# A two-layer attention and expert kernel: splits and scatters spread over the latent attention's steps, background loads cut into pieces

**Profile.** How to read it: one execution, slowest core, us unless ns; L and a number is a source line. 1 busy time by engine, 2 the same in 40 slices (tenths; PEclk the granted TensorE clock), 3 DMA queues, 4 the chain that set the end, 5 groups by cost and what they waited for, 6 DMA issues and landing times. The chain is left out here.

```text
span 683.9 us, 13187 instructions
## 1 busy us (share of the span) xinstructions
PE 584.8 (86%) x3766; PEld 521.3 (76%) x3766; DVE 494.0 (72%) x1613; ACT 399.6 (58%) x1112; POOL 415.3 (61%) x373
## 2 busy tenths in 40 slices
PE   2777899998898989789799897889948998889896
PEld 2655798897787988578688786678836897789886
DVE  5668788787776877596456555987754755899996
ACT  2622656666665666675446454532233963899995
POOL 0305967878878684064666677546265886775753
PEclk9658999999999999899999999999969999999999
DMA  9234434233221124444855862101009990033000
GB/s 293 75 129 128 130 111 128 77 114 85 83 74 32 40 72 153 143 123 144 270 176 161 314 206 61 47 24 38 16 1 280 124 167 0 2 47 64 17 17 17
DMA packets 45878, 71.56 MB, mean 105 GB/s; under 512 B 4336, under 2 KB 34928, under 8 KB 45296
## 3 DMA queue, kind: packets, MB, share of 16 engines
q1 hardware_dynamic: 44272, 66.53, 34.0%
q0 software_dynamic: 1536, 4.20, 1.9%
HBM read 51.04 MB, written 15.47 MB: 97 GB/s over the span
## 5 line engine op out<-in xcount | busy, mean ns | idle before, releaser
L1341 POOL TENSOR_TENSOR rw2l<-raw,rw2h 128x1024 fp32r<-128x1024 f32 x23 | 57.3, 2493 | 65.5 <-ACT rw2h L1258 65.5
L1902 POOL TENSOR_TENSOR pn<-ex,rs 128x384 f32<-128x384 f32 x64 | 52.8, 827 | 37.4 <-DVE rs L1837 37.3
L887 POOL TENSOR_TENSOR pn<-sm,rs 128x384 f32<-128x384 f32 x64 | 53.0, 828 | 31.2 <-DVE rs L729 16.1
L817 ACT CAST cxh<-c_ps 128x256 fp32r<-128x256 f32 x64 | 23.8, 372 | 59.3 <-PE c_ps L681 59.2
L897 POOL TENSOR_TENSOR qt<-qt,bt 64x512 f32<-64x512 f32 x32 | 40.9, 1279 | 17.1 <-DMA bt<-st 11.0
L1258 ACT CAST rw2h<-raw 128x1024 fp32r<-128x1024 f32 x23 | 24.1, 1047 | 35.0 <-PE rd_ps L186 29.4
L904 POOL TENSOR_TENSOR ql<-qt,qh 128x512 fp32r<-128x512 f32 x32 | 41.3, 1290 | 4.7 <-ACT qh L845 2.4
L670 PE MATMUL t_ps<-ident,pn 128*128 128x128 f32 x192 | 32.3, 277 | 11.1 <-POOL pn L887 9.2
L1787 ACT ACTIVATE ex<-sm,nm 128x256 f32<-128x256 f32 x64 | 33.1, 516 | 13.0 <-DVE nm L1832 12.7
L184 PE MATMUL o_ps<-wvh,cxh 128*128 128x256 f32 x128 | 39.9, 312 | 0.6 <-DVE XR L736 0.4
L1725 PE MATMUL t_ps<-ident,pn 128*128 128x128 f32 x192 | 32.8, 280 | 8.6 <-DVE ptl L1842 8.0
(11 more groups left out here) (334 smaller groups left out, 2482.9 us busy)
## 6 DMA issues: line engine op xcount, KB each, us to landing
raw<-in_w SPq DMA_DIRECT2D x23, 512.0 KB, 3.9
raw<-in_w SPq DMA_DIRECT2D x8, 1024.0 KB, 5.2
pk<-in_pairs SPq DMA_DIRECT2D x8, 832.0 KB, 4.5
bt<-st SPq DMA_DIRECT2D x64, 64.0 KB, 2.0
qs<-heads SPq DMA_DIRECT2D x6, 512.0 KB, 16.8
kz<-heads SPq DMA_DIRECT2D x24, 128.0 KB, 10.6
expert_rows<-zero SPq DMA_DIRECT2D x1, 2944.0 KB, 15.6
xg<-expert_rows SPq DMA_DIRECT2D x23, 128.0 KB, 3.4
```

The source lines that it names most:

```text
L887: nc.gpsimd.tensor_mul(pn[u % 2][:].rearrange("p (i c) -> p i c", c=P), ex[u % NS][:].rearrange("p (i c) -> p i c", c=P), rs[u % NS][:].un ...
L1341: nc.gpsimd.tensor_sub(w2l[i % 3][:], raw2[i % 3][:], w2h[i % 2][:]).then_inc(w2_lo, 1)
L1902: nc.gpsimd.tensor_mul(pn[u % 3][:].rearrange("p (i c) -> p i c", c=P), ex[u % 4][:, 0:LIVE].rearrange("p (i c) -> p i c", c=P), rs[u % 4] ...
```

**Old kernel.**

| what | us |
|---|---|
| median of 3 executions | 681.67 (680.43 to 687.34) |
| the profiled execution, its time | 685.73 |
| the profiled execution, its span | 683.9 |
| busy: PE, PE's weight loads | 584.8, 521.3 |
| busy: DVE, ACT, POOL | 494.0, 399.6, 415.3 |

**Reference program.**

```python
# tokens: 4 x 256, width 256; layer 0 has MLA attention (16 heads, batches of 256) and experts, both on xn
xn = _layernorm(x)
x = x + _L0_attn_ref(xn, ...) + _L0_ffn_ref(xn, ...)
xn = _layernorm(x)
x = x + _L1_attn_ref(xn, ...) + _L1_ffn_ref(xn, ...)

# _L0_attn_ref, after the low-rank projections and the rotary embedding
scores = jnp.einsum('bhqd,bhkd->bhqk', query, key_s) * SCALE
scores = jnp.where(causal[None, None], scores, -jnp.inf)
probs = jax.nn.softmax(scores, axis=-1)
attn = jnp.einsum('bhqk,bhkd->bhqd', probs, v)
return attn.transpose(0, 2, 1, 3).reshape(B, S, H * VD) @ o_w.T

# _L0_ffn_ref: 8 experts, two per token, and one shared expert of width 1024
top_logits, top_indices = jax.lax.top_k(x @ router_w, 2)
scores = jax.nn.softmax(top_logits, axis=-1)
for e in range(8):
    g, u = jnp.split(permuted * mask @ w1[e], 2, axis=-1)
    out = out + jnp.where(mask, (jax.nn.silu(g) * u) @ w2[e], 0.0)
shared = jax.nn.silu(x @ w_gate) * (x @ w_up) @ w_down
```

**Modification.** In `latent_attention` the four splits of 128x1024 of the up-projections (ACT, then POOL) become sixteen of a quarter, eight at every fourth step from 24 to 52 and eight at the last steps of the pipeline (58 to 65), with POOL two steps behind ACT. The sixteen scatters, issued two or three together at one step of eight, are issued one at a time at odd steps from 13 to 57. Five of the ten routing parts on DVE go from the steps before 0 to steps 2, 4, 6, 8 and 10. The write of the split tokens to HBM goes behind the first pair's swaps on the SP queue. For the first four units ACT does the exponentials earlier in its step.

In `routed_experts` the loads of the shared expert's first half and of the tokens are cut into pieces, one per tile, from tile 9 to tile 20; the second half's weights and `w_qkv` are loaded behind the last tile's store. The shared expert's first four splits are made during the last tiles, by ACT and DVE, and no longer at the head of `shared_expert`.

```diff
@@ -534,6 +534,7 @@
         HEAD = 3
+        PARTS = [i - LEAD - HEAD for i in range(5)] + [2, 4, 6, 8, 10]
@@ -561,9 +562,14 @@
-        def scatters(p):
-            return 2 * NT * max(0, p - 1) // (PAIRS - 1)
+        QUARTER = 2 * INTER // 4
+        SPLITS = [24 + 4 * q for q in range(8)] + [U - 6 + q for q in range(8)]
+        SCATTERS = [13 + 2 * (i * 22 // 15) for i in range(2 * NT)]
+        def quarter(w, q):
+            m = slice(q % 8 // 2 * QUARTER, (q % 8 // 2 + 1) * QUARTER)
+            return w[:, q // 8, q % 2, m]
@@ -580,9 +586,10 @@
-                for i, x in enumerate((L.XTh, L.XTl)):
-                    sp.dma_start(L.spill[i], x[:].bitcast(F32)).then_inc(L.spilled, 16)
                 for p in range(PAIRS):
+                    if p == 1:
+                        for i, x in enumerate((L.XTh, L.XTl)):
+                            sp.dma_start(L.spill[i], x[:].bitcast(F32)).then_inc(L.spilled, 16)
                     for a in range(4 * p, 4 * p + 4):
@@ -790,8 +797,8 @@
                         probs_lo(step - 5)
-                    if 0 <= step + LEAD + HEAD < Routing.PARTS:
-                        L.routing.part(dve, step + LEAD + HEAD)
+                    if step in PARTS:
+                        L.routing.part(dve, PARTS.index(step))
@@ -844,12 +851,11 @@
-                def expert_hi(e, h):
-                    act.wait_ge(L.raw_landed[e], 16)
+                def expert_hi(q):
+                    act.wait_ge(L.raw_landed[q // 8], 16)
                     act.wait_ge(L.spilled, 16 * 2)
-                    m = slice(h * INTER, (h + 1) * INTER)
-                    nc.scalar.copy(L.w1h[:, e, :, m], L.raw1[:, e, :, m]).then_inc(early_hi, 1)
+                    nc.scalar.copy(quarter(L.w1h, q), quarter(L.raw1, q)).then_inc(early_hi, 1)
@@ -858,6 +864,8 @@
                         probs_hi(step - 5)
+                    if 0 <= step - 2 < 4:
+                        exp(step - 2)
                     if piece(n - 4):
@@ -866,10 +874,10 @@
                         fold_v_hi(n - 1)
-                    if 0 <= step - 2 < U:
+                    if 4 <= step - 2 < U:
                         exp(step - 2)
-                    if step % 8 == 3 and 3 <= p < 3 + 2 * EARLY:
-                        expert_hi((p - 3) // 2, (p - 3) % 2)
+                    if step in SPLITS:
+                        expert_hi(SPLITS.index(step))
@@ -905,12 +913,18 @@
-                def early(e, h):
-                    m = slice(h * INTER, (h + 1) * INTER)
-                    pool.wait_ge(early_hi, 2 * e + h + 1)
-                    nc.gpsimd.tensor_sub(L.w1l[:, e, :, m], L.raw1[:, e, :, m],
-                                         L.w1h[:, e, :, m]).then_inc(early_lo, 1)
-                    pool.wait_ge(early_lo, 2 * e + h + 1)
+                def early(q):
+                    pool.wait_ge(early_hi, q + 1)
+                    nc.gpsimd.tensor_sub(quarter(L.w1l, q), quarter(L.raw1, q), quarter(L.w1h, q)).then_inc(early_lo, 1)
+                    pool.wait_ge(early_lo, q + 1)
+                def scatter(i):
+                    if i == 0:
+                        pool.wait_ge(L.xs_clear, 16)
+                        pool.wait_ge(L.routing.routed, 1)
+                    nc.gpsimd.indirect_dma_start(
+                        L.xs, bass.IndirectOffsetOnAxis(ap=L.rows[:, i // NT, i % NT:i % NT + 1], axis=0),
+                        L.xn[:, i % NT, :], None).then_inc(L.scattered, 16)
@@ -925,17 +939,11 @@
                         rotary_lo(folded_q(n - 2))
-                    if step % 8 == 5 and 3 <= p < 3 + 2 * EARLY:
-                        early((p - 3) // 2, (p - 3) % 2)
-                    if step % 8 == 4 and 0 <= p < PAIRS:
-                        if p == 1:
-                            pool.wait_ge(L.xs_clear, 16)
-                            pool.wait_ge(L.routing.routed, 1)
-                        for i in range(scatters(p), scatters(p + 1)):
-                            nc.gpsimd.indirect_dma_start(
-                                L.xs, bass.IndirectOffsetOnAxis(ap=L.rows[:, i // NT, i % NT:i % NT + 1], axis=0),
-                                L.xn[:, i % NT, :], None).then_inc(L.scattered, 16)
-                        issued = scatters(p + 1)
+                    if step - 2 in SPLITS:
+                        early(SPLITS.index(step - 2))
+                    if step in SCATTERS:
+                        scatter(SCATTERS.index(step))
+                        issued += 1
@@ -1107,6 +1115,11 @@
     IDENT = L.ident[:]
+    W1 = KD * 2 * INTER
+    L.shared_hi, L.shared_lo = (
+        [L.within(f"{name}{e}", [P, KD, 2 * INTER], F32R, (2 * e + i) * W1, L.room_at) for e in range(ES)]
+        for i, name in enumerate(("w1h", "w1l")))
+    L.shared_split_hi, L.shared_split_lo = L.sem("w1_hi"), L.sem("w1_lo")
     with ExitStack() as ctx:
@@ -1153,12 +1166,20 @@
             def _(sp):
-                def shared(dst, src, e):
-                    sp.dma_start(dst[e][:], L.dram[src][E + e].rearrange("(k p) n -> p k n", p=P)).then_inc(
-                        L.shared_landed[e], 16)
-                def reload(i, x):
-                    sp.dma_start(x[:].bitcast(F32), L.spill[i]).then_inc(L.reloaded, 16)
+                def shared_up(e, q):
+                    h, k = q // KD, q % KD
+                    m = slice(h * INTER, (h + 1) * INTER)
+                    sp.dma_start(L.shared1[e][:, k, m], L.dram["w1"][E + e, k * P:(k + 1) * P, m]).then_inc(
+                        L.up_landed[e], 16)
+                def shared_down(e, q):
+                    j = slice(q * JI // 2, (q + 1) * JI // 2)
+                    src = L.dram["w2"][E + e].rearrange("(k p) n -> p k n", p=P)
+                    sp.dma_start(L.shared2[e][:, j, :], src[:, j, :]).then_inc(L.shared_landed[e], 16)
+                def reload(i, x, q):
+                    k, t = q // 2, slice(q % 2 * CH, (q % 2 + 1) * CH)
+                    sp.dma_start(x[:, k, t].bitcast(F32), L.spill[i, :, k, t]).then_inc(L.reloaded, 16)
@@ -1169,28 +1190,33 @@
-                    if i == T // P + 1:
+                    first = T // P + 1
+                    if i == first:
                         sp.wait_ge(u_done, T // P)
-                        shared(L.shared1, "w1", 0)
-                        reload(0, L.XTh)
+                    if 0 <= i - first < 4:
+                        shared_up(0, i - first)
+                    if 4 <= i - first < 8:
+                        reload(0, L.XTh, i - first - 4)
                     if i == 2 * T // P + 1:
                         sp.wait_ge(u_done, 2 * T // P)
-                        shared(L.shared1, "w1", 1)
-                        reload(1, L.XTl)
-                    if i == 2 * T // P + 3:
-                        sp.wait_ge(u_done, 2 * T // P + 2)
-                        for e in range(ES):
-                            shared(L.shared2, "w2", e)
-                    if i == 2 * T // P + 4:
+                    if 8 <= i - first < 12:
+                        reload(1, L.XTl, i - first - 8)
+                    if i == 2 * T // P + 5:
                         sp.wait_ge(u_done, 2 * T // P + 3)
-                        sp.dma_start(L.w_qkv[:], L.dram["w_qkv"].rearrange("j (k p) n -> p j k n", p=P)).then_inc(
-                            L.qkv_landed, 16)
+                        shared_down(0, 0)
+                        shared_down(0, 1)
                     if i >= 3:
...
                             tern.load(sp, n)
+                for q in range(2 * KD):
+                    shared_up(1, q)
+                for q in range(2):
+                    shared_down(1, q)
+                sp.dma_start(L.w_qkv[:], L.dram["w_qkv"].rearrange("j (k p) n -> p j k n", p=P)).then_inc(
+                    L.qkv_landed, 16)
@@ -1251,6 +1277,14 @@
                     nc.scalar.copy(L.w1h[:, e, :, m], L.raw1[:, e, :, m]).then_inc(w1_hi, 1)
+                def shared_w1(q):
+                    h, k = q // KD, q % KD
+                    m = slice(h * INTER, (h + 1) * INTER)
+                    act.wait_ge(L.up_landed[0], 16 * 4)
+                    act.wait_ge(u_done, TILES - 5)
+                    nc.scalar.copy(L.shared_hi[0][:, k, m], L.shared1[0][:, k, m]).then_inc(L.shared_split_hi, 1)
@@ -1290,6 +1324,8 @@
                         tern.place(act, m)
+                    if 0 <= s - (TILES - 4) < 2 * KD:
+                        shared_w1(s - (TILES - 4))
@@ -1297,6 +1333,15 @@
                     nc.vector.tensor_sub(L.w1l[:, e, :, m], L.raw1[:, e, :, m], L.w1h[:, e, :, m]).then_inc(w1_lo, 1)
+                def shared_w1(q):
+                    h, k = q // KD, q % KD
+                    m = slice(h * INTER, (h + 1) * INTER)
+                    dve.wait_ge(L.shared_split_hi, q + 1)
+                    dve.wait_ge(u_done, TILES - 4)
+                    nc.vector.tensor_sub(L.shared_lo[0][:, k, m], L.shared1[0][:, k, m],
```

(14 more changed lines are left out.)

**Forecast.** It took long instructions off the main work, on engines that run in order, to delay whatever waits. Gains of 7.5 + 3 + 5 + 3 + 1 = 19.5 us, less 2 us, gave 664 us, range 654 to 675.

**Effect.** New time over old: 0.9738, so faster.

The kernel after takes 663.44 us (median of 5, 661.5 to 667.91) where the kernel before took 681.67 us. The ratio is 0.9738, 95% interval 0.9701 to 0.9776, so the kernel is 2.6% faster.

What follows compares the result with a forecast made beforehand.

Steps and rivals of the forecast that it cites:

- whose length was lost: Attention, three 30 us stretches: 10.2 us lost; POOL's four splits, 2.384 us each, 9.5 us in all, each cost about its whole length.
- quarters find room between steps: Attention: POOL is busy only 24 of 30 us, so quarter splits fit between steps, and half go to the pipeline's drain.
- the attention's term: Attention: splits cut into quarters, half of them moved to the pipeline's drain, win 7.5 us.
- The first steps: Attention's start: POOL waited 11.0 us for swapped rows behind the tokens' write; moving that write and half the routing wins 3 us.
- The routed tiles: Experts: stores late behind bulk loads cost DVE 6.6 us and PE 4.5 us; loading in pieces wins 5 us.
- Into the shared expert: Shared expert's start: four of eight low parts, 688 ns each, move ahead of the barrier, winning 3 us there.
- the shared expert 0.8 and not 1: Shared expert, later on: moving four of the eight low parts ahead of the barrier wins another 1 us.
- The 2 us that I took off for late loads: Second half's loads, now behind the last tile, compete with the gathers; 2 us taken off the gain.
- The way to end slower that I named: Late loads hold up the shared expert's splits and gathers, attention waits return at PE's other inputs; ends near 690 us.

**Why the prediction was right, and which of its steps were not.**

The predicted 664 us, range 654 to 675, holds the measured 663.44 us. That it came out so close is in part luck: two of its terms had the wrong sign, one left out the dearer work, and the errors cancelled.

**The main cause.** The time fell because GpSimd's background work in the latent attention no longer stands in bunches between two normalizations, and half of the split work left the full pipeline for its drain, the last steps in which fewer stages have work. Between the normalizations of units 24 and 53 (of 64) the kernel went from 103.1 to 88.4 us, 14.7 us less. With only the scatters put back in twos and threes this stretch took 96.1 us and the kernel 678.36 us; with only the whole splits put back it took 93.3 us and the kernel 671.11 us. The two together account for 7.7 + 4.9 = 12.6 of the 14.7 us. The other 2.1 us appear only in the kernel before, where both are bunched. It also differs in smaller moves, of which the write and the routing parts left the stretch as it was (88.3 us with them put back). TensorE's granted clock was 0.98 in it and 1.00 after, with 0.50 near its end (243 to 245.3 us), but the normalizations came 2.3 us apart there, as closely as anywhere.

**The step that went wrong: whose length was lost.** I put 10.2 us of lost time in three stretches down to the four splits of 2.384 us, each at its whole length. The scatters stood in the same stretches, two or three at a time at 1.0 us each with 0.3 us between, and I gave them no price; I took the stretch from 120 to 150 us as free of losses, though scatters stand in it too. Beside scatters one at a time, whole splits made the stretch 4.9 us longer (93.3 against 88.4 us); beside grouped scatters they made it 7.0 us longer (103.1, the kernel before, against 96.1 us). Grouping the scatters cost 7.7 us beside quarters and 9.8 us beside whole splits. So the scatters were the larger part either way, and the 7.5 us that I counted for the splits were 4.9 to 7.0. What a whole split costs against no split at all was not measured, so that 10.2 us lay near the splits' 9.5 us shows nothing.

**The step "quarters find room between steps".** It does not hold once the bunches are gone. With all sixteen quarters in the full pipeline, none in the drain, the stretch took 92.2 us: 5.2 us more of GpSimd's time cost 3.8 us, while whole splits cost 4.9. Counted up to the last normalization, so that the last quarters are in as well, whole splits cost 4.9 us and the sixteen quarters 4.6. So cutting alone won 0.3 to 1.1 us; moving half of the quarters to the drain won the rest. GpSimd was busy only 24 of 30 us before because it waited for engines that it had itself held up (in the stretch ACT waited 11.7 us for GpSimd's rotary sums and PE 8.3 us for its normalizations; after, 1.6 us and nothing in the list); after, it is busy up to 26.9 of 30 us. ACT's halves of the splits moved with GpSimd's in these runs, so how much of this is ACT's is not shown apart.

Each scatter held GpSimd for 1.0 us, and its rows landed 2.5 us after the issue (median, before). "GPSIMD Engine Reference" of the Trainium skill, in its section "When to use GPSIMD", says that the descriptors of a DMA issued through GpSimd are generated by a pair of its cores. The 1.0 us of each scatter on GpSimd's row of the trace is in line with it, but the row does not show what the time was spent on.

**The size of the attention's term.** I counted 7.5 us. The stretch gave 14.7 us and the end of the attention 1.2 us more, but units 0 to 24 took back 4.6 us; the net is 11.3 us (the last normalization starts at 256.8 and not 268.1 us). In units 0 to 24, where no whole split stands, one scatter at a time won next to nothing: 72.6 us with the tokens' write and the routing parts put back, 72.8 before.

**The first steps: 3 us forecast, 5.0 us lost.** I put the 11.0 us that GpSimd waited for swapped rows down to the tokens' write to HBM ahead of them on the queue, and moved the write behind the first pair's swaps. The first of these waits is still 7.5 us (7.4 before), so it is not the write's. The last one, 2.6 us, did go: the fourth rotary addition starts at 62.6 us and not 65.7. Yet the first normalization starts at 69.4 us in both traces, since it then waits for DVE:

```profile
69.40 0.83 POOL L895 TENSOR_TENSOR pn<-sm,rs 128x384 f32<-128x384 f32 x1 [3.44 <-DVE rs L736]
```

TensorE's granted clock was 0.50 around there. The kernel with the bulk loads back has the same code here; it had full clock and normalized unit 0 at 67.1 us (first after, then that kernel):

```profile
64.00:66.00 2.00, 2.00 (x8) 1.82 (x8) 1.71 (x6) 0.54 (x1) 1.27 (x1) 0.50 1.01 244
```

```profile
64.00:66.00 2.00, 2.00 (x14) 1.78 (x13) 1.55 (x7) 1.78 (x6) 1.29 (x1) 1.00 1.01 293
```

So the moves can win some 2 us up to unit 0, but unit 1 gives them back: the write now stands ahead of the second pair's swaps, GpSimd waited 2.7 us for these in after and 5.0 us in the other kernel, and unit 1 came at 74.2 and 74.3 us (71.7 before). With write and routing parts put back, unit 24 came at 141.8 and not 146.8 us; six traces with the write moved have it at 145.7 to 148.4. So this term had the wrong sign. Write and routing parts were only put back together, so their shares are open.

**The routed tiles: 5 us forecast, 8.9 won** from the first result copy to the last. The mechanism was right. With the bulk loads back, this stretch took 110.2 us and not 102.7, and DVE again waited 5.2 us for one tile's store. Over all tiles its waits for stores were 15.5 us before, 4.1 us after and 15.5 us again with the bulk loads back. The size was low because I gave the second group of bulk loads 0.5 us beside 4.5 us for the first. Counted from 0, copies 6 to 8 took 14.8 us and take 10.9; copies 14 to 17, around the second group, took 20.1 us and take 15.4. The longest landing of a result store fell from 9.4 to 5.5 us.

"DMA: Bandwidth & Descriptors" of the Trainium skill, in "Queues, rings and completion order", says that on each DMA engine the descriptors of a queue are consumed in ring order. The 5.2 us wait for a 128 KB store issued right behind two loads of 1 MB is in line with it.

**Into the shared expert: 3 us forecast, 1.5 us lost.** The splits did leave the path, but the seven late transfers (the second half's weights and `w_qkv`) came onto it. SyncE issued them for 3.4 us (394.08 to 397.45 us) ahead of the barrier for which every engine waits. With them issued behind the barrier, the passage took 1.4 us in place of 4.8; against the 3.3 us before, that leaves 1.9 us for the moved splits and not 3. The shared expert took 77.2 us in place of 78.6; in its first 8 us TensorE's granted clock was 1.00 there and 0.79 in after, where TensorE had stood idle for 4.8 us. The 2 us that I took off for late loads was meant for their landing; the cost was in their issue.

In all: the attention gave 11.3 us and not 7.5 + 3, the tiles 8.9 us and not 5, the passage -1.5 and not 3, the shared expert 0.8 and not 1; the stretch from the last normalization to the first result copy and the rest of the kernel took 1.7 us more in these two executions. That is 17.8 us of span. The way to end slower that I named did not happen: the late loads did not hold up the shared expert's stretch, which took 78.6 to 78.7 us in four of the five kernels that have them ahead of the barrier (79.4 before). It took 80.2 us in the fifth, the one with the scatters grouped, which is the same there; the cause of that is open.

**What to carry to other kernels.**

In a software pipeline, background work costs an in-order engine in two ways: as a bunch, which starves its consumers and comes back as its own waits, and as a sum, once the bunches are gone; spread it one piece per step, and put what can wait into the pipeline's drain. Cutting the same work into shorter pieces won little here by itself. When several kinds of background work share a stretch, a lost time that matches one kind's length proves nothing: undo one kind at a time. And look at what a queue issues ahead of a barrier: seven issues of 0.47 us held all engines for 3.4 us, and the same transfers issued right behind the barrier did not lengthen the stage there.

**What the runs showed of the hardware that was not expected.**

A split of a quarter of the columns takes 734 ns on GpSimd and the whole one 2,384 ns, so four quarters take 2.94 us, 0.55 us more. From the two, a column costs (2384 - 734) / 768 = 2.15 ns and an instruction some 184 ns whatever its size. Short pieces are not free on an engine that is nearly full.

The stretch from the last normalization to the first result copy took 33.8 us in after and 30.0 us with all quarters in the middle, though the first tile's instructions are the same. Two things differ. The first is TensorE's granted clock, the third number from the right (after, then the other kernel):

```profile
270.00:274.00 4.00, 3.88 (x9) 3.13 (x10) 2.78 (x4) 3.29 (x5) 0.00 (x0) 0.50 0.94 323
274.00:278.00 4.00, 4.00 (x19) 3.21 (x19) 2.43 (x3) 4.00 (x7) 0.38 (x1) 0.85 0.43 138
```

```profile
274.00:278.00 4.00, 3.44 (x10) 2.71 (x10) 3.25 (x4) 3.25 (x5) 0.00 (x0) 0.57 0.83 280
278.00:282.00 4.00, 4.00 (x22) 3.29 (x21) 2.67 (x3) 4.00 (x7) 0.00 (x0) 1.00 0.65 192
```

PE had been nearly idle in both ahead of the first tile. In after all of the first twelve products ran at 0.50, the 1.2 GHz level, and took 5.3 us; in the other kernel the clock rose among them and they took 4.4 us. That is 0.9 of the 3.8 us.

The rest, 2.9 us, lies in DVE's work behind them. There three of DVE's subtractions took 1.85, 3.42 and 2.83 us while GpSimd did its own subtractions beside them; their median is 1.22 us, and the longest in the other kernel took 1.62 us. The longest one in after started 0.09 us behind GpSimd's:

```profile
281.70 2.42 POOL L1388 TENSOR_TENSOR rw2l<-raw,rw2h 128x1024 fp32r<-128x1024 f32 x1 [0.92 <-ACT rw2h L1292]
281.79 3.42 DVE L1335 TENSOR_TENSOR w1l_all<-raw,w1h_all 128x1024 fp32r<-128x1024 f32 x1
```

DVE had no idle time from there to the result copy in after, so what its subtractions lost came onto the copy. That GpSimd's instruction is what held DVE's is read from these times; no run moved one of them alone. The spans of after and of this kernel agree (666.1 us) while their medians differ by 5.2 us, so one traced execution does not rank the two.
